# Gate entry with two output units side by side, and a longer lead of output products

### What is the reference?

```python
# layer 0: attention over T, mixed across channels, added to x
v = gn(x); xi = einsum('bcft,hc->bhft', v, w_in)          # 8 heads
q, k = split(einsum('bct,dc->bdt', xr, w_qk))
attn = softmax((q @ k.T + bias) * scale)
x = x + einsum('bhft,ch->bcft', attn @ v, w_out)          # the output product
# layer 1: gate
u = gn(x)
gate = sigmoid(einsum('bcnd,ed->bcne', u, W) + b)         # 1024 x 1024 weights
gated = u * gate
x = x + where(abs(gated) < threshold, 0, gated)
```

### What was edited?

For chunk 0, units 0 and 1 (`FIRST = 2`) are computed together, block by block: output product k + 2, head products of block k for both units, then the head x rest products of block k - 1. Output products of chunk 0 turn through two banks (4 and 5), later ones through three. Of chunk 1 the first four output products stand in unit 2, the others in units 3 to 6, and each later one in a unit one earlier than before; the loops of ScalarE, VectorE and GpSimd are shifted likewise, by one block. The transposed halves of o stand in banks 2, 3 and 6, 7. ScalarE copies the parts 2 and 3 of o behind the eight normalisations, and VectorE takes the rest of part 1 at block 4. TensorE runs six more idle products, in three places. In head 0, GpSimd's first rest of p waits for VectorE's rest of block 0.

```diff
+FIRST = 2
...
+        OWN_PAIR = (2, 6)
+        def wait_u_head(eng, k):
+            if k % 2 == 0:
+                eng.wait_ge(gh_rdy, k // 2 + 1)
+            else:
+                eng.wait_ge(gh_act, k // 2 + 1)
+        def out_bank(n):
+            return bank(4 + n % 2) if n < TB else bank(4 + n % 3)
...
 def outproj(cc, k):
-                if n >= 3:
+                if n == TB:
+                    pe.wait_ge(os_lo, NCH)
+                if n >= TB:
                     pe.wait_ge(x1_done, n - 2)
+                elif n >= 2:
+                    pe.wait_ge(x1_done, n - 1)
...
-            idle_products(bank(5), 1)
+            idle_products(bank(5), 2)
             pe.wait_ge(mom_rdy, 2)
...
-            for k in range(TB):
-                outproj(0, k)
-            for n in range(PIECES):
+            idle_products(bank(1), 1)
+            outproj(0, 0)
+            outproj(0, 1)
+            idle_products(bank(1), 4)
+            def first_units(k, l, wp, gp):
+                for e in range(FIRST):
+                    mm = pe.matmul(bank(e), wp[:, k, e * P:(e + 1) * P], gp[0][:, k, :],
+                                   start=(k == 0 and l == 0), stop=(k == TB - 1 and l == 2))
+                    if k == TB - 1 and l == 2:
+                        mm.then_inc(mm_rdy, 1)
+            for k in range(TB + 1):
+                if k + 2 < TB:
+                    outproj(0, k + 2)
+                if k < TB:
+                    wait_u_head(pe, k)
+                    first_units(k, 0, WH, GH)
+                    first_units(k, 1, WL, GH)
+                if k:
+                    wait_u_rest(pe, 0, k - 1)
+                    first_units(k - 1, 2, WH, GL)
+            for n in range(FIRST, PIECES):
                 cc, e, a, z = piece(n)
                 s = cc % 2
                 if n >= 4:
                     pe.wait_ge(gate_rdy, n - 3)
-                elif n % 2 == 0:
-                    pe.wait_ge(os_lo, n + 2)
+                elif n == 2:
+                    pe.wait_ge(os_lo, 2)
                 for k in range(TB):
-                    if k == TB // 2 and cc + 1 < NCH:
-                        outproj(cc + 1, e)
+                    if n == FIRST and k >= TB - 2 - FIRST:
+                        outproj(1, k - TB + 2 + FIRST)
+                    elif k == TB // 2 and FIRST < n < UNITS - TB - 1:
+                        outproj((n + 1) // TB + 1, (n + 1) % TB)
...
 scalar, after the table load for the root
-            for cc in range(NCH):
+            own_head(0)
+            own_head(1)
...
             for k in range(TB):
                 normalise(0, k)
+            own_head(2)
+            own_head(3)
+            normalise(1, 0)
             for n in range(PIECES):
                 cc, e, a, z = piece(n)
-                if cc + 1 < NCH:
-                    normalise(cc + 1, e)
+                if n + 1 < UNITS - TB:
+                    normalise((n + 1) // TB + 1, (n + 1) % TB)
...
 gpsimd, in head
                 for j in pool_rests(cur):
+                    if cur == 0 and j == POOL_J[0]:
+                        wait_rest(pool, 0, 0)
                     p_rest_pool(cur, j)
...
+            rest(1, 0)
             for n in range(PIECES - 1):
                 cc, e, a, z = piece(n)
-                if cc + 1 < NCH:
-                    rest(cc + 1, e)
+                if n + 1 < UNITS - TB:
+                    rest((n + 1) // TB + 1, (n + 1) % TB)
...
 vector, after the second norm
-            for k in range(1, 4):
-                x1(0, k)
-                if k == 2:
-                    own_rest(1)
+            x1(0, 1)
             for k in range(TB):
                 if k % 2 == 0:
                     head_part(0, k)
...
-                if k + 4 < TB:
-                    x1(0, k + 4)
+                if k + 2 < TB:
+                    x1(0, k + 2)
+                if k == 4:
+                    own_rest(1)
             for cc in range(2, NCH):
                 own_rest(cc)
+            x1(1, 0)
+            head_part(1, 0)
             for n in range(PIECES):
                 cc, e, a, z = piece(n)
-                if cc + 1 < NCH:
-                    x1(cc + 1, e)
-                    head_part(cc + 1, e)
+                if n + 1 < UNITS - TB:
+                    x1((n + 1) // TB + 1, (n + 1) % TB)
+                    head_part((n + 1) // TB + 1, (n + 1) % TB)
```

More of the change, by code:

```diff
@@ L790, in _ @@
                 for k in range(TB):
-                    mm = pe.transpose(bank(2 * b + k // 4)[:, (k % 4) * P:(k % 4 + 1) * P],
+                    mm = pe.transpose(bank(OWN_PAIR[b] + k // 4)[:, (k % 4) * P:(k % 4 + 1) * P],
                                       xrT[:, k, b * P:(b + 1) * P], ident)
@@ L807, in outproj @@
                     for r in range(2):
-                        mm = pe.matmul(bank(4 + n % 3)[:, r * CH // 2:(r + 1) * CH // 2], oN[2 * (cc - 1) + r][:, k * P:(k + 1) * P],
+                        mm = pe.matmul(out_bank(n)[:, r * CH // 2:(r + 1) * CH // 2], oN[2 * (cc - 1) + r][:, k * P:(k + 1) * P],
                                        KN[:, :, :].rearrange("p f c -> p (f c)"), start=True, stop=True)
@@ L812, in outproj @@
                 for l, part in enumerate((KH, KL)):
-                    mm = pe.matmul(bank(4 + n % 3), oS[:, cc, k * P:(k + 1) * P], part[:, :, :].rearrange("p f c -> p (f c)"),
+                    mm = pe.matmul(out_bank(n), oS[:, cc, k * P:(k + 1) * P], part[:, :, :].rearrange("p f c -> p (f c)"),
                                    start=l == 0, stop=l == 1)
                 mm.then_inc(op_rdy, 1)
-            idle_products(bank(5), 1)
+            idle_products(bank(5), 2)
             pe.wait_ge(mom_rdy, 2)
-            pe.matmul(bank(7)[:, 0:2 * TB], gavg, mom[:, :, :].rearrange("p a k -> p (a k)"),
+            pe.matmul(bank(0)[:, 0:2 * TB], gavg, mom[:, :, :].rearrange("p a k -> p (a k)"),
                       start=True, stop=True).then_inc(gm_rdy, 1)
-            for k in range(TB):
-                outproj(0, k)
-            for n in range(PIECES):
+            idle_products(bank(1), 1)
[19 more added lines that the diff above has]
+            for n in range(FIRST, PIECES):
                 cc, e, a, z = piece(n)
@@ L976, in _, with own_head @@
             load_table(ACT.Sqrt)
-            for cc in range(NCH):
+            def own_head(cc):
                 rows = slice(64 * (cc % 2), 64 * (cc % 2) + 64)
                 act.wait_ge(own_rdy, cc // 2 + 1)
-                nc.scalar.activation(oS[rows, cc, :], pair(2 * (cc // 2))[rows, :], ACT.Copy).then_inc(os_hi, 1)
+                nc.scalar.activation(oS[rows, cc, :], pair(OWN_PAIR[cc // 2])[rows, :], ACT.Copy).then_inc(os_hi, 1)
+            own_head(0)
+            own_head(1)
             act.wait_ge(var_rdy, 2)
@@ L1391, in own_rest @@
                 dve.wait_ge(os_hi, cc + 1)
-                nc.vector.tensor_tensor(oS[rest, cc, :], pair(2 * (cc // 2))[rows, :], oS[rows, cc, :],
+                nc.vector.tensor_tensor(oS[rest, cc, :], pair(OWN_PAIR[cc // 2])[rows, :], oS[rows, cc, :],
                                         ALU.subtract).then_inc(os_lo, 1)
@@ L1402, in x1 @@
                 dve.wait_ge(op_rdy, n + 1)
-                nc.vector.scalar_tensor_tensor(out=cols, in0=bank(4 + n % 3), scalar=1.0 / WO_UP, in1=cols,
+                nc.vector.scalar_tensor_tensor(out=cols, in0=out_bank(n), scalar=1.0 / WO_UP, in1=cols,
                                                op0=ALU.mult, op1=ALU.add).then_inc(x1_done, 1)
             dve.wait_ge(gm_rdy, 2)
-            step(nc.vector.scalar_tensor_tensor(out=gm[:, :, :], in0=bank(7)[:, 0:2 * TB].rearrange("p (a k) -> p a k", a=2),
+            step(nc.vector.scalar_tensor_tensor(out=gm[:, :, :], in0=bank(0)[:, 0:2 * TB].rearrange("p (a k) -> p a k", a=2),
                                                 scalar=1.0 / TOK, in1=first[:, :, :], op0=ALU.mult, op1=ALU.add))
```

### What does the profiler show before the change?

How to read it: one execution, slowest core, us unless ns; L and a number is a source line. 1 busy time by engine, 2 the same in 40 slices (tenths; PEclk the granted TensorE clock), 3 DMA queues, 4 the chain that set the end, 5 groups by cost and what they waited for, 6 DMA issues and landing times.

```text
span 496.7 us, 9724 instructions; the slowest of 8 cores (490.8 to 496.7 us)
## 1 busy us (share of the span) xinstructions
PE 455.2 (92%) x3916; PEld 246.0 (50%) x3916; DVE 358.4 (72%) x543; ACT 313.7 (63%) x450; POOL 189.2 (38%) x143
## 2 busy tenths in 40 slices
PE   0789979879999999999999997799999999999995
PEld 0234346436565656565656565244444444444444
DVE  1397868998898989898989988976654444443234
ACT  2549856969798989888888876833434334332222
POOL 0000025525171818171817680324444434433222
PEclk9989989989999999999999999799999999999999
DMA  7999936000505141423020440131111111111111
GB/s 201 330 335 331 316 109 128 4 7 1 160 16 121 55 110 65 95 81 86 5 74 8 159 182 1 33 85 42 65 42 44 64 44 43 65 42 44 63 44 63
DMA packets 22844, 46.74 MB, mean 94 GB/s; under 512 B 8768, under 2 KB 11328, under 8 KB 21776
## 3 DMA queue, kind: packets, MB, share of 16 engines
q1 hardware_dynamic: 22800, 46.13, 30.4%
HBM read 34.93 MB, written 8.42 MB: 87 GB/s over the span
## 4 chain that ended last, share of the span: by engine, by line
PE 78%; DVE 15%; DMA 4%; issue 1%; ACT 1%; SPq 0%; DVEq 0%; ACTq 0%
PE ps L840 34%; PE ps L627 7%; DVE mxp L1259 5%; PE ps L656 4%; PE ps L696 4%; PE ps L697 4%; DVE area L1276 3%; PE ps L577 3%; PE ps L582 3%; PE ps L720 3%; PE ps L722 2%; DMA xT<-x 2%; PE ps L728 2%; PE ps L701 2%; DMA area<-area 2%; PE ps L545 2%
## 5 line engine op out<-in xcount | busy, mean ns | idle before, releaser
L840 PE MATMUL ps<-area,WH 128*128 128x512 f16 (+1 forms) x528 | 154.7, 376 | 0.0
L840 PE MATMUL ps<-area,WL 128*128 128x512 f16 (+1 forms) x264 | 99.2, 376 | 0.0
L1034 POOL TENSOR_TENSOR area<-area 128x1024 f16<-128x1024 f32 x25 | 54.3, 2173 | 87.4 <-ACT area L957 87.3
L1259 DVE TENSOR_REDUCE mxp<-ps 128x1 f32<-128x512 f32 x128 | 80.1, 679 | 3.3 <-PE ps L660 2.6
L840 PEld LDWEIGHTS ps<-area,WH 128*128 128x128 f16 x528 | 51.9, 98 | 55.5 <-issue 2.2
L957 ACT ACTIVATE area<-area 128x1024 f16<-128x1024 f32 x64 | 67.6, 1057 | 13.5 <-PE ps L728 12.2
L952 ACT ACTIVATE area<-ps 128x512 f32<-128x512 f32 x128 | 68.9, 588 | 8.7 <-PE ps L701 3.9
L1116 POOL TENSOR_TENSOR yT<-xrT,xT 128x512 f32<-128x512 f32 (+1 forms) x32 | 40.1, 1252 | 81.7 <-DVE xrT L1443 81.7
L1276 DVE TENSOR_TENSOR area<-area 128x1024 f16<-128x1024 f32 x39 | 60.1, 1542 | 8.9 <-ACT area L957 8.6
L1441 DVE TENSOR_TENSOR xrT<-area,yT 128x512 f32<-128x512 f32 (+1 forms) x33 | 30.7, 930 | 44.0 <-ACT yT L1008 43.3
L656 PE MATMUL ps<-area 112*128 112x512 f16 x128 | 47.2, 383 | 5.1 <-DVE area L1247 1.9
(11 more groups left out here) (175 smaller groups left out, 785.3 us busy)
## 6 DMA issues: line engine op xcount, KB each, us to landing
xT<-x SPq DMA_DIRECT2D x16, 1024.0 KB, 15.2
xT<-x_own SPq DMA_DIRECT2D x8, 1024.0 KB, 6.8
out<-yT SPq DMA_DIRECT2D x31, 256.0 KB, 2.5
xT<-W SPq DMA_DIRECT2D x8, 512.0 KB, 4.7
WL<-w_qk SPq DMA_DIRECT2D x1, 1792.0 KB, 22.2
area<-bias_vectors SPq DMA_DIRECT2D x16, 96.0 KB, 3.4
area<-area SPq DMA_DIRECT2D x24, 64.0 KB, 2.3
area<-bias_vectors SPq DMA_DIRECT2D x16, 48.0 KB, 6.0
```

The source lines that it names most:

```text
L840: mm = pe.matmul(bank(n % 4)[:, 0:z - a], wp[:, k, e * P:(e + 1) * P], gp[s][:, k, a:z], start=(k == 0 and l == 0), stop=(k == TB - 1 and ...
L1034: nc.gpsimd.tensor_tensor(Plo[j % 2], P32[j % 2], Phi[j % 2], ALU.subtract).then_inc(lo_pool, 1)
L1259: nc.vector.tensor_reduce(mxp[:, i, half:half + 1], MB, AX.X, ALU.max).then_inc(m_free, 1)
```

### How long did it take before?

| | before |
|---|---|
| time, median of 3 | 497.72 us (496.19 to 497.95) |
| profiled execution, time | 498.6 us |
| profiled execution, span of the slowest core (core 3) | 496.7 us |
| spans of the 8 cores | 490.8 to 496.7 us |
| PE busy | 455.2 us (92%) |
| DVE busy | 358.4 us (72%) |
| ACT busy | 313.7 us (63%) |
| POOL busy | 189.2 us (38%) |
| PE matmuls of line 840 (gate) | 154.7 + 99.2 us busy, 792 instructions |

### What happened to the run time?

New time over old: 0.9913, so faster.

| | before | after |
|---|---|---|
| time, median of 11 runs each | 497.94 us (lowest 495.38) | 493.52 us (lowest 490.79) |
| ratio after / before | | 0.9913, 95% interval 0.9894 to 0.9932 |
| profiled execution, time | 498.6 us | 492.65 us |
| profiled execution, span of the slowest core | 496.7 us (core 3) | 490.7 us (core 5) |
| spans of the 8 cores | 490.8 to 496.7 us | 488.1 to 490.7 us |

The kernel is faster by 0.9%, 4.3 us by the ratio. In the two profiled executions the eight cores end within 2.6 us of each other after the change and 5.9 us before; in other runs of the changed kernel they lie up to 5.5 us apart (487.6 to 493.1 us in the one of 495.04 us).

A forecast was written before the change was run, and what follows sets the result against it. TensorE was taken as the limit from its first gate product on; 4.0 to 4.4 us gained at the gate's entry, less 1.3 us of waiting, net 2.8 us, head 0 nothing, gave 494.8 us, range 492.2 to 497.8.

The forecast's parts named there:

- TensorE begins the first two units as soon as one block is there: At the gate's entry, units 0 and 1 start about 313.5 us and end near 326.5 us, gaining 4.0 to 4.4 us.
- Part is given back: DVE's loop (5.14 us a unit) starts later, so TensorE waits 1.3 us in unit 8 for chunk 1's last rest.
- the forecast's bad case: Half clock moves into the side-by-side products, DVE's later loop stalls units 8 and 16 by 3 us each; 499.5 us; slower 0.09.
- A net 2.8 us from the gate on the slowest core: Gate entry's gain of 4.0 to 4.4 us less 1.3 us of waiting; a little less on cores without half clock.
- The half clock of the first twelve gate products: At the gate's start, twelve products take 5.03 us instead of 2.59 us, losing about 2.4 us, mostly on the slowest core.
- the limit from its first gate product on: In the gate, TensorE was taken as the limit through 33 units of 24 products, each product 0.216 us.
- The added idle products fill waits: Idle products added on TensorE, 1.53 us for four instructions, were said to fill waits.
- Head 0 on GpSimd counts for nothing: In attention's head 0, the change on GpSimd (POOL) was priced at nothing.
- its gate term: The gate's new entry: 4.0 to 4.4 us gained, 1.3 us given back, net 2.8 us on the slowest core.

### Why was the prediction right in its time, and where it was wrong?

The kernel went from 497.94 to 493.52 us, ratio 0.9913 (0.9894 to 0.9932); 494.8 us was forecast, range 492.2 to 497.8, faster. **The main cause is the gate's new way in**: from the first transpose of o to the end the typical core took 191.19 us before and 188.74 us after, and 188.73 us when the gate part was the only change, for a ratio of 0.9921 (0.9887 to 0.9955). **A second cause was put at nothing in the forecast**: one wait that orders two operations in attention's head 0. Added to the kernel before by itself it gave a ratio of 0.9958 (0.9925 to 0.9990), 2.1 us.

- *TensorE begins the first two units as soon as one block is there.* Right. Forecast was a first gate product 8.9 us behind the first transpose (313.5 less 304.6 us) and both units done 21.9 us behind it; measured were 8.66 us and 21.6 us. In the kernel before the first gate product came 12.8 to 13.2 us behind.
- *Part is given back, since VectorE's loop begins later and keeps a pace of 5.14 us a unit, so TensorE waits in unit 8.* Right in place and cause, 1.3 us forecast, 1.0 to 1.1 us measured on every core, and no wait in unit 16, for which the forecast's bad case had 3 us. With the four output products that feed that loop one block earlier the wait fell to 0.40 us and the gate stretch to 188.06 us.
- *A net 2.8 us from the gate on the slowest core, a little less on cores that had no half clock in the gate products.* The mechanism was right. The gate stretch, from the first transpose of o to the end, gave 3.3 us on the core that was slowest (192.09 us, against 188.80 us on the slowest core after) and 2.45 us on the median core.
- *The half clock of the first twelve gate products loses about 2.4 us, mostly on the slowest core.* Too large. These products were slower by that much, but the core's gate stretch was only 0.9 us longer than the median one (192.09 against 191.19 us), and other cores had part of these products at half clock too, at no cost. With the clock held full in the old order TensorE waited 1.5 us in unit 0 for VectorE's rests, so that much of the lost time had been waiting time anyway. In the old order TensorE was thus not the limit from its first gate product on, as the forecast had it.
- *The added idle products fill waits.* Right, but their weight was not priced. Without them 1.8 us of the gate's 2.45 us were gone: the granted clock fell to half on seven of eight cores just as the two units ran, and the gate stretch was 190.53 us; the one core that kept its clock had 188.64 us. This was the bad case that the forecast named, the half clock in the side-by-side products, and the idle products are what kept it away. It is not that the clock alone gives the time: with the old order and the clock held full on all cores the gate stretch was 191.12 us, nothing gained, and the kernel's ratio 0.9989 (0.9963 to 1.0016). The new order makes the clock worth something, and the clock is what the new order lives on.
- *Head 0 on GpSimd counts for nothing.* This step failed. VectorE and GpSimd share the subtractions that leave the rest of the softmax's p behind its f16 head, and the first of each collide when GpSimd's starts first: on five of the eight cores before, GpSimd's had started ahead of VectorE's, and VectorE's took 2.6 us instead of 1.22 us. These cores took 205.1 to 207.6 us from head 0's row maximum to the transposes, the three others 203.8 to 204.1 us. With VectorE's put first, no core had the collision, and all eight took 203.8 to 204.1 us. The collision in this form costs a core 1.4 us. The core that set the time before, core 3 with 207.59 us, had lost 3.8 us: 1.4 us by the collision, 1.1 us in the same head with a granted clock that fell right behind it, and 1.3 us in two later heads in which TensorE waited 1.1 and 0.6 us for a transfer. Table by stage, kernel before, core 3 and then core 1, which had the collision and kept its clock:

```profile
core 3: us, PE busy (x) PEld busy (x) DVE busy (x) ACT busy (x) POOL busy (x), PEclk, DMA share, GB/s
...
107.00:112.00 5.00, 4.70 (x47) 2.88 (x45) 4.29 (x7) 3.98 (x6) 0.00 (x0) 0.66 0.01 3
```

```profile
core 1: us, PE busy (x) PEld busy (x) DVE busy (x) ACT busy (x) POOL busy (x), PEclk, DMA share, GB/s
...
107.00:112.00 5.00, 5.00 (x77) 3.52 (x76) 4.94 (x9) 4.97 (x7) 0.82 (x1) 1.00 0.01 3
```

The prediction read core 3 for its sums, core 1 for one row on the clock, and both only around the gate. The spans of the cores, 490.8 to 496.7 us, were the sign that the slowest core lost time that others did not, and all eight gate stretches lay within 1.03 us of each other, so most of the spread stood ahead of the gate. The wait for a transfer is not touched by the change: with GpSimd's wait alone two cores without the collision still took 205.2 and 205.4 us in attention, with such waits of 0.6 to 1.5 us. The changed kernel's profiled execution had none above 0.5 us, which is luck. What delays the transfer, and whether the collision brings the clock down, stays open.

The forecast took 2.8 us off the time, and the ratio is worth 4.3 us. The missing 1.5 us can't be put down to head 0: the gate's part alone, with the collision back on six cores, was already worth 3.9 us (2.2 to 5.6 us by its interval), and its ratio, 0.9921, is not to be told from the 0.9913 of the whole. Added up, the two parts alone would give 6.0 us. What the wait adds on top of the gate's part is shown in the attention stretch, 205.44 us in the median without it and 203.82 us with it, but not in the time. The forecast held in its range because its gate term, the larger one, was close.

### What carries over to other kernels?

Where the slowest of several cores sets the time, compare the same stretch on all cores before pricing a change: a chance order of two operations costs only those cores on which it falls badly, and one wait that fixes the order was worth 2.1 us here, where the rework of the gate's entry was worth 3.9 us. Where operations of VectorE and GpSimd that both read SBUF can meet, put the one ahead whose delay lengthens the stretch: VectorE's delay cost 1.4 us here, GpSimd's nothing (203.8 us with its operation stretched to 2.87 us). When work is moved into a time of waits, look at the granted clock there and fill what gaps remain. A half clock costs only what no other wait would have taken: in the old order holding it full gained nothing. And follow what the moved products feed, since a loop that starts later, with a pace only a little faster than TensorE's (5.14 against 5.40 us a unit here), catches up only slowly.

### What did the runs show of the hardware that was not expected?

- The granted clock fell although TensorE never idled for long: in the changed kernel without its idle products, gaps of 0.92 and 0.86 us between short bursts stood ahead of the fall on core 5. Another core had gaps of 0.91 and 0.85 us at the same instructions and kept full clock, so the gaps alone don't settle it.
- The cost of the collision between VectorE's and GpSimd's first rests of p depends on the head start: VectorE's 1.22 us became 2.60 us where GpSimd led by 0.61 us and 3.10 us where it led by 0.10 us. In both VectorE's operation ended 1.08 us behind GpSimd's.
- In the eight profiled executions, those of all kernels here, 18 of 64 cores had the collision. On four of these the granted clock fell to half between 10 and 16 us behind head 0's row maximum, on none of the 46 others. Core 3 before is one; it took 24.52 us to the next head's maximum where cores with the same head start of GpSimd and full clock took 23.4 us.
- VectorE's busy time rose from 358.4 to 368.8 us with the same 543 instructions, and the gate stretch was shorter all the same: the operation that gates (L1441 before, L1491 after) went from a mean of 930 ns to 1,373 ns. It takes 0.69 us by itself and up to 1.64 us beside a rest of GpSimd, and it met one in 23 units instead of 10.

```profile
L1491 DVE TENSOR_TENSOR xrT<-area,yT 128x512 f32<-128x512 f32 (+1 forms) x33 | 45.3, 1373 | 23.2 <-ACT yT L1054 20.0
```
